# Layers 3 and 4: b2 spread in PSUM by two turns of its column in place of an identity product

## The edit

b2 is loaded as a column, one value to a partition, where before a row of it was laid into every partition. `bias2` transposes that column, broadcast along the free axis, twice with the identity, once for each graph of the pair. Only the first of the two has the start flag; `mlp_out` is as before.

```diff
-        b2_bc = sb("b2_bc", [P, P])
+        b2_col = sb("b2_col", [P, 1])
...
-                                 (b2_bc[:, :], d["L2_gnn_b2"].partition_broadcast(P)),
+                                 (b2_col[:, :], d["L2_gnn_b2"].rearrange("(p a) -> p a", a=1)),
...
                 need(pe, q_x3, p - 1)
-                add((banks[2], banks[6])[p % 2][:, 0:2 * P], ident[:, :],
-                    b2_bc[:, :].rearrange("p (a n) -> p a n", a=1).to_broadcast([P, 2, P]), True)
+                for j in range(2):
+                    mm((banks[2], banks[6])[p % 2][:, j * P:(j + 1) * P], b2_col[:, :].to_broadcast([P, P]), ident[:, :],
+                       start=j == 0, stop=True, is_transpose=True, skip_group_check=True)
```

## What the kernel has to compute

```python
def _L2_gnn_ref(x, adj, eps, W1, b1, W2, b2):
    aggregated = jnp.einsum('bnm,bmd->bnd', adj, x)
    h = (1.0 + eps) * x + aggregated
    h = jax.nn.relu(h @ W1 + b1)
    return h @ W2 + b2
...
    h = jnp.maximum(_layernorm(x, axis=-1), 0.0)
    x = x + _L2_gnn_ref(h, adj, ...)
    h = jnp.maximum(_layernorm(x, axis=-1), 0.0)
    x = x + _L3_gnn_ref(h, adj, ...)
```

## Baseline

| what | value |
|---|---|
| time, median of 3 runs | 739.64 us (737.86 to 740.67) |
| the profiled execution's own time | 740.03 us |
| its span | 738.3 us |
| PE busy | 686.8 us (93%) |
| DVE busy | 653.8 us (89%) |
| ACT busy | 466.9 us (63%) |
| POOL busy | 249.6 us (34%) |
| `bias2`: 64 matmuls of 256 columns | 19.1 us busy |
| `turn_n3`: 64 matmuls of 128 columns | 17.6 us busy |

### One profiled run, no edit

One profiled execution on the slowest core, in us unless ns is written; L12 is line 12 of the kernel. 1 busy time (PEld: TensorE's weight loads), 2 busy tenths in 40 slices (PEclk: granted clock), 3 DMA queues, 4 the chain that ended last, 5 costly groups with the idle time before them and its releaser, 6 DMA issues. The chain is left out here.

```text
span 738.3 us, 19698 instructions
## 1 busy us (share of the span) xinstructions
PE 686.8 (93%) x4870; PEld 613.3 (83%) x4870; DVE 653.8 (89%) x3043; ACT 466.9 (63%) x1464; POOL 249.6 (34%) x564
## 2 busy tenths in 40 slices
PE   5999999999999988899888899899888999999997
PEld 4999999999988877788777777788777789999984
DVE  6999999999948888888888888888888779999986
ACT  3899999999974444433444434444444478888874
POOL 5566666666536300020001000000000058776752
PEclk9999999999999999987999999999999999999999
DMA  5345444443325664433244334433232132444423
GB/s 157 109 105 131 122 120 104 119 103 103 79 55 133 121 79 123 138 86 87 75 123 113 82 78 123 123 99 87 68 106 66 57 99 73 134 127 123 137 80 94
DMA packets 120280, 76.42 MB, mean 104 GB/s; under 512 B 29129, under 2 KB 111565, under 8 KB 119797
## 3 DMA queue, kind: packets, MB, share of 16 engines
q1 hardware_dynamic: 117640, 73.26, 37.7%
q0 software_dynamic: 1440, 1.38, 1.6%
q10 hardware_dynamic: 1088, 0.52, 0.3%
HBM read 53.78 MB, written 21.33 MB: 102 GB/s over the span
## 5 line engine op out<-in xcount | busy, mean ns | idle before, releaser
L1188 PE MATMUL bank<-xh,w_t 128*128 128x128 f32 (+1 forms) x642 | 133.4, 295 | 5.3 <-ACT xh L766 0.3
L777 ACT ACTIVATE rg<-bank,bias 128x64 f32<-128x64 f32 x128 | 40.3, 315 | 151.9 <-PE bank L1188 151.9
L1188 PEld LDWEIGHTS bank<-xh,w_t 128*128 128x128 f32 x642 | 97.0, 193 | 22.8 <-DVE xh L1057 21.6
L660 POOL TENSOR_TENSOR rs<-mv,epsc 128x2 f32<-128x2 f32 x96 | 22.3, 233 | 202.0 <-DVE mv L1111 201.1
L627 POOL DMA_DIRECT2D bdiag<-an_scr x36 | 22.0, 617 | 172.9 <-DVE xh L1083 160.8
L1188 PE MATMUL bank<-terms,w_t 128*128 128x64 f32 x254 | 55.1, 299 | 25.8 <-DVE terms L1050 24.6
L1188 PEld LDWEIGHTS bank<-terms,w_t 128*128 128x128 f32 x254 | 38.7, 192 | 46.2 <-DVE terms L1050 45.5
L663 POOL TENSOR_TENSOR rs<-rs,mhalf 128x2 f32<-128x2 f32 x96 | 72.5, 755 | 7.5
L1071 DVE TENSOR_TENSOR wide<-first,xh 128x384 f32<-128x384 f32 (+3 forms) x126 | 65.3, 518 | 4.5 <-DVE xh L1057 0.3
L798 ACT ACTIVATE hc<-bank,bias 128x64 f32<-128x64 f32 x128 | 40.2, 314 | 44.9 <-PE bank L1188 42.9
L1276 PE MATMUL bank<-below,ident 128*128 128x128 f32 x392 | 67.2, 285 | 0.2 <-ACT slots L791 0.2
(11 more groups left out here) (152 smaller groups left out, 2185.9 us busy)
## 6 DMA issues: line engine op xcount, KB each, us to landing
first<-c_scr SPq DMA_DIRECT2D x15, 320.0 KB, 3.6
first<-c_scr SPq DMA_DIRECT2D x15, 288.0 KB, 3.5
first<-in_adj_dram SPq DMA_DIRECT2D x64, 64.0 KB, 2.0
at_scr<-slots SPq DMA_DIRECT2D x64, 64.0 KB, 2.0
ae_scr<-slots SPq DMA_DIRECT2D x64, 64.0 KB, 2.0
an_scr<-first SPq DMA_DIRECT2D x64, 64.0 KB, 2.0
bdiag<-ae_scr SPq DMA_DIRECT2D x32, 128.0 KB, 2.2
bdiag<-at_scr SPq DMA_DIRECT2D x32, 128.0 KB, 2.4
```

Of the source, the lines that this page charges most:

```text
L660: g.tensor_tensor(rs[:, :, 0:1], mv[:, :, 1:2], epsc[:, 0:2].rearrange("p (a b) -> p a b", b=1), ALU.add).then_inc(q_ve[i], 1)
L777: a.activation(rg[:, :], bR[:, col:col + T], ACT.Sigmoid, bias=bias[:, 2:3]).then_inc(s_r2, 1)
L1188: return mm(out_, l, r, start=start, stop=True, skip_group_check=True)
```

## Forecast, written ahead of the run

PE was taken to bound layers 3 and 4, with DVE second and nearly level after the change. Gains of 3.8 us (steady pairs) and 0.8 us (first pairs) made 4.6 us off 739.64: 735.0 us, 733.0 to 738.2 in 8 of 10 cases.

## Timing with the edit

Change in run time: -0.82%.

With the change the kernel takes 732.72 us (median, 731.22 to 733.54, 6 runs); the kernel before, measured beside it, takes 738.27 us (737.08 to 740.67, 6 runs). The ratio is 0.9918 with a 95% interval of 0.9899 to 0.9938. That is 5.55 us by the medians, and faster by over 0.5%.

What follows compares the result with a forecast made beforehand.

Steps and rivals of the forecast that it cites:

- The main cause: Spreading b2 in layers 3 and 4: two turns replace the identity product, and PE gains 0.21 us a pair.
- The price of the turns: PE's step for b2: two single-pass turns of 128 columns take 0.22 us, against 0.43 us for the identity product.
- the other load of b2: Load of b2 as a column, far ahead of its use: it should cost nothing.
- The way to the other side: PE's turns: broadcast weights or switching hold PE 0.25 us a turn, not 0.11; pair grows 0.07 us, time near 742 us.
- DVE's floor: DVE in layers 3 and 4: 4.17 less 0.18, about 3.99 us a pair, making DVE the second bound.
- PE's new 3.96: PE in layers 3 and 4: its floor for a pair after the change would be 3.96 us.
- the steady part: About 25 of the 32 pairs in layers 3 and 4: 0.15 us a pair gained, 3.8 us.
- nearly level: PE and DVE after the change: floors of 3.96 and about 3.99 us a pair, so 0.15 us a pair was counted.
- The first pairs: First four or five pairs, with DVE busy only 18.47 of 20.00 us: 0.2 us kept each, some 0.8 us.
- the time that was subtracted from: Whole kernel before the change: 739.64 us, from which the forecast took 4.6 us.

## Looking back

### Why the prediction was wrong

**The main cause was forecast rightly.** The kernel is faster because the step that spreads b2 holds PE for 0.22 us a pair in place of 0.43, and PE bounds layers 3 and 4 before and after the change: its step from pair to pair fell from 4.16 to 3.95 us. Putting back PE's time alone, with four turns in place of two and all else as after, brought the kernel to 738.15 us, against 737.57 before (ratio 1.0005, interval 0.9988 to 1.0021). It brought the stage from its first to its last product with W1 to 120.18 us, where it took 120.05 before and 114.71 after. The price of the turns held (two at 0.22 us forecast, 0.22 measured), and no run shows a cost of the other load of b2, which was judged to be nothing. The way to the other side, in which a turn was to hold PE for 0.25 us, was rightly given little weight: a turn holds it for 0.11.

**The term that was mis-sized is DVE's floor.** The prediction took DVE's 4.17 us a pair, subtracted the 0.18 us of idle time that the trace puts ahead of the addition of x3, and got 3.99 us, above PE's new 3.96. From that it let only 0.15 of the 0.21 us through in the steady part, 3.8 us for 25 pairs. Its own floor would have let 0.18 through; the other 0.03 it took off because the two engines were "nearly level", with no row for it. Measured were 0.20 us a pair and 5.25 us in 26 steps. DVE's pace without a wait is 3.88 us, below PE's 3.95, so it took nothing from the gain: with b2 left out altogether, and so with PE's step at 3.73 us, a pair took 3.88 us from 660 to 680 us and DVE was busy for 20.00 of the 20 us. The error is in how idle time was read. Instructions of DVE overlap in the trace when nothing holds them: in the kernel after, the addition ahead of x3 (L1093) lasts 0.41 us and the next one, L1126, starts 0.32 us after it. In the kernel before, L1126 started at 663.52 us, 0.59 us after this row:

```profile
662.93 0.41 DVE L1093 TENSOR_TENSOR x_res<-x_res,bdiag 128x256 f32<-128x256 f32 x1
```

The wait cost 0.59 less 0.32, that is 0.27 us, and not the 0.19 us in the bracket, which counts only from the end of L1093; 4.16 less 0.27 is 3.89. On this the Trainium skill agrees, in "Perfetto Trace Analysis", section "Optimizing Scalar/DVE Operations": the overhead of a DVE instruction shows in its profiled latency at about twice the time for which it keeps the engine busy, since the half that waits for the acknowledgement of the writes overlaps with the next instruction. The overlap here is 0.41 less 0.32, that is 0.09 us.

**The trace of before held the answer.** After a late load of layer 2's states, DVE of the kernel before had one stretch without a wait for PE:

```profile
680.32 0.42 DVE L1093 TENSOR_TENSOR x_res<-x_res,bdiag 128x256 f32<-128x256 f32 x1 [0.66 <-DMA bdiag<-h_scr]
680.66 0.41 DVE L1126 TENSOR_TENSOR x_res<-x_res,bank 128x256 f32<-128x256 f32 x1
...
684.54 0.41 DVE L1126 TENSOR_TENSOR x_res<-x_res,bank 128x256 f32<-128x256 f32 x1
```

684.54 less 680.66 is 3.88 us: DVE's pace when PE does not hold it, the number that the prediction lacked.

**The first pairs gave less than forecast.** The prediction counted 0.8 us for four or five pairs, since DVE had room there and it took PE for the bound. The row that it read for this, 600 to 620 us, holds these pairs only up to 608.74 us. From the first product with W1 to the sixth only 0.09 us was gained. PE's step for b2 did not set the pace there. These five steps took 13.28 us before and 13.19 after; with four turns in place of two they took 13.29, and with b2 left out altogether 13.31. What kept its distance is ACT's relu of the hidden layer (L820), whose result the product with W2 reads. ACT of the kernel before:

```profile
604.46 0.84 ACT L820 ACTIVATE bdiag<-bank,bcol 128x256 f32<-128x256 f32 x2
...
607.33 0.81 ACT L820 ACTIVATE bdiag<-bank,bcol 128x256 f32<-128x256 f32 x2
```

ACT of the kernel after:

```profile
603.44 0.84 ACT L820 ACTIVATE bdiag<-bank,bcol 128x256 f32<-128x256 f32 x2
...
606.30 0.81 ACT L820 ACTIVATE bdiag<-bank,bcol 128x256 f32<-128x256 f32 x2
```

and of the kernel without b2:

```profile
605.02 0.84 ACT L820 ACTIVATE bdiag<-bank,bcol 128x256 f32<-128x256 f32 x2
...
607.88 0.81 ACT L820 ACTIVATE bdiag<-bank,bcol 128x256 f32<-128x256 f32 x2
```

The relu starts 2.87, 2.86 and 2.86 us apart, and ACT of the kernel after is busy for 5.85 of the 6.00 us from 604 to 610 us. PE of that kernel in the same stretch:

```profile
604.07 0.38 PE L1463 MATMUL bank<-ident,b_col 128*128 128x128 f32 x2
604.33 0.71 PE L1188 MATMUL bank<-w,bdiag 128*128 128x128 f32 x4
604.88 0.65 PE L1455 MATMUL bank<-bdiag,w 128*128 128x256 f32 x2
605.36 0.59 PE L1456 MATMUL bank<-bdiag,w 128*128 128x256 f32 x2
```

The two turns, the products with W2 and the first product with W1 follow one another at 0.26, 0.55 and 0.48 us, where without a wait they stand at 0.22, 0.45 and 0.43 us: 0.19 us more, nearly all of the 0.21 gained. The product with W2 starts 0.05 us after the relu's end (604.28 to 604.33); in the kernel before it started 0.23 us after it (605.30 to 605.53), with the identity product in between. That PE's step for b2 does not set the pace here is shown by the runs. That ACT does is read from these times and the program, and no run shortened ACT. The chain that ended last still names PE for this stretch; the waits are short and lie under matmuls in flight.

**The sum.** The predicted time was 735.0 us with 733.0 as the lower end, and 732.72 was measured. Of the 2.3 us between, 1.37 come from the time that was subtracted from, which is chance: the 3 runs of before had a median of 739.64 us, the 6 runs beside the result 738.27. The other 0.95 us is gain: 4.6 us forecast, 5.55 measured, with 1.45 us too little for the steady part, 0.7 too much for the first pairs, and some 0.2 us at the end of the stage that was not counted. That the two main errors have opposite signs, and so cancel in part, is luck.

### What to carry to other kernels

To find the floor of an engine that is the second bound, don't subtract the idle times that a trace shows from its period: add up distances from start to start of its instructions where nothing holds them, or look for a stretch in which it catches up after a stall. A busy share near 100% doesn't say which engine sets the pace. Here DVE stood at 19.95 us of 20 and still had 0.07 us a pair to spare, and PE of the kernel before stood at 12.00 us of 12 from 598 to 610 us, where leaving out the whole step shortened nothing (13.28 us before, 13.31 without b2). A broadcast of a column into PSUM was cheaper here by turns of that column than by an identity product in float32, by half for the same 256 columns (0.22 us in place of 0.43), and what that saves counts only where PE itself holds the pace.

### What the runs showed of the hardware that was not expected

- DVE starts its next instruction before the one ahead has ended by the trace: 0.32 to 0.33 us after the start of an addition of 256 columns that lasts 0.41 to 0.42 us, though both work on the same tensor (on other graphs of it). The Trainium skill, "VectorE: DVE Perf Modes", section "The DRAIN you can't avoid", has the next operation start only when the pipe is empty, or earlier where it is not held; starts of 0.08 to 0.09 us ahead of the recorded end fit the second.
- A late load of one pair's states (0.83 us of wait on DVE in the kernel after) hardly moved PE, which had pairs in store: among its steps of 3.95 us one of 4.05 us follows it, and it is put down to the load by its time alone. DVE made the time up at 3.87 to 3.88 us a pair.
